# Order of products, lifted x and moved squares in a two-layer CIN tower

**Profiler page.** One profiled execution on the slowest core, in us unless ns is written; L12 is line 12 of the kernel. 1 busy time (PEld: TensorE's weight loads), 2 busy tenths in 40 slices (PEclk: granted clock), 3 DMA queues, 4 the chain that ended last, 5 costly groups with the idle time before them and its releaser, 6 DMA issues.

```text
span 2032.2 us, 28187 instructions
## 1 busy us (share of the span) xinstructions
PE 2006.1 (99%) x6984; PEld 1311.7 (65%) x6984; DVE 1951.0 (96%) x977; ACT 1703.4 (84%) x3095; POOL 1672.0 (82%) x828
## 2 busy tenths in 40 slices
PE   7899999999999999999999999999999999999999
PEld 3566666666666666666666666666666666666664
DVE  4999999999999999999999999999999999999991
ACT  3888888888888888888888888888888888888872
POOL 2788988988988988988988988988988988988850
PEclk9899999999999999999999999999999999999999
DMA  8877877877877777777777777777777778777740
GB/s 202 185 160 160 174 168 162 173 168 160 174 167 164 170 166 165 172 166 166 171 166 166 171 166 165 171 166 165 169 168 166 169 167 166 168 166 169 167 94 0
DMA packets 122274, 330.19 MB, mean 162 GB/s; under 512 B 25873, under 2 KB 42417, under 8 KB 122258
## 3 DMA queue, kind: packets, MB, share of 16 engines
q1 hardware_dynamic: 112370, 318.96, 72.6%
q0 software_dynamic: 8192, 8.40, 2.1%
q10 hardware_dynamic: 1696, 2.64, 0.4%
HBM read 313.12 MB, written 16.78 MB: 162 GB/s over the span
## 4 chain that ended last, share of the span: by engine, by line
PE 98%; ACT 1%; DMA 1%; issue 0%; SPq 0%; POOL 0%; DVE 0%; DVEq 0%; POOLq 0%
PE acc L598 95%; PE acc L587 1%; PE h_a L672 1%; PE acc L672 1%; PE h_b L672 1%; DMA front<-x_twice 0%; ACT acc L730 0%; ACT h_b L711 0%; ACT high L692 0%; POOL gath L305 0%; DMA ids_sb<-in_ids 0%; DMA gath<-in_tables,rows_sb 0%; DMA x_twice<-gath 0%; ACT h_a L721 0%; PE acc L593 0%
## 5 line engine op out<-in xcount | busy, mean ns | idle before, releaser
L317 POOL TENSOR_TENSOR low<-cut,high 128x1024 fp32r<-128x1024 f32 x504 | 1193.9, 2402 | 240.2 <-PE acc L598 101.1
L692 ACT ACTIVATE high<-cut 128x2048 fp32r<-128x2048 f32 x378 | 725.3, 1919 | 153.5 <-DVE cut L479 139.6
L598 PE MATMUL acc<-whole,w_sb 128*128 128x512 f32 x1764 | 797.5, 592 | 0.0
L598 PE MATMUL acc<-high,w_high 128*128 128x512 f32 x1512 | 553.0, 447 | 10.0 <-ACT acc L730 8.5
L598 PEld LDWEIGHTS acc<-whole,w_sb 128*128 128x128 f32 x1764 | 333.2, 189 | 321.7 <-issue 302.0
L305 POOL DMA_INDIRECT gath<-in_tables,rows_sb x256 | 470.8, 1839 | 70.0 <-issue 63.2
L598 PE MATMUL acc<-high,w_low 128*128 128x512 f32 x1512 | 468.7, 391 | 0.0
L598 PE MATMUL acc<-low,w_high 128*128 128x512 f32 x1512 | 404.9, 390 | 0.0
L598 PEld LDWEIGHTS acc<-high,w_high 128*128 128x128 f32 x1512 | 280.8, 189 | 167.4 <-issue 113.2
L479 DVE TENSOR_TENSOR cut<-x,front 128x2048 f32<-128x2048 f32 x126 | 321.0, 2548 | 4.9 <-DMA front<-x_twice 4.9
L598 PEld LDWEIGHTS acc<-high,w_low 128*128 128x128 f32 x1512 | 284.5, 188 | 63.3
(11 more groups left out here) (62 smaller groups left out, 1176.0 us busy)
## 6 DMA issues: line engine op xcount, KB each, us to landing
front<-x_twice SPq DMA_DIRECT2D x504, 256.0 KB, 6.0
back<-x_twice SPq DMA_DIRECT2D x252, 512.0 KB, 8.4
x<-x_twice SPq DMA_DIRECT2D x252, 128.0 KB, 2.6
x_twice<-gath SPq DMA_DIRECT2D x256, 64.0 KB, 1.6
gath<-in_tables,rows_sb POOLq DMA_INDIRECT x256, 6.9
back<-x_twice SPq DMA_DIRECT2D x8, 256.0 KB, 9.5
front<-x_twice ACTq DMA_DIRECT2D x8, 128.0 KB, 5.8
front<-x_twice SPq DMA_DIRECT2D x8, 128.0 KB, 7.1
```

The source lines that it names most:

```text
L317: op = pool.tensor_tensor(l[:, e, :], made(c, unit)[:, e, :], h[:, e, :].bitcast(f32), ALU.subtract)
L598: last = pe.matmul(acc[:, cols], w, x[:, cols], start=start, stop=stop)
L692: act.activation(h[:, 0:n, :], made(c, unit)[:, 0:n, :], ACT.Copy).then_inc(high_made, 1)
```

**Starting point.**

| what | value |
|---|---|
| time, median of 3 runs | 2036.17 us |
| time of the profiled execution | 2034.08 us |
| its span | 2032.2 us |
| TensorE busy | 2006.1 us (99%) |
| VectorE busy | 1951.0 us (96%) |
| ScalarE busy | 1703.4 us (84%) |
| GpSimd busy | 1672.0 us (82%) |
| granted clock of TensorE, mean | 0.997 |
| low of the squares on VectorE (L516), mean of one | 1217 ns |
| VectorE's largest wait inside its products (L479) | 4.9 us in all |

**Task.**

```python
e = jnp.stack([tbl_f[ids[:, f]] for f in range(32)], axis=1)   # (1024, 32, 64)
x0 = h = e
for i in range(2):
    z = jnp.einsum('bhd,bmd->bhmd', h, x0).reshape(batch, H * 32, 64)
    out = jax.nn.relu(jnp.einsum('bcd,oc->bod', z, Ws[i]) + bs[i][None, :, None])
    # layer 0: the first 64 rows of out are the next h, the other 64 go to the result
    # layer 1: all 128 rows go to the result
z = jnp.sum(jnp.concatenate(finals, axis=1), axis=-1)          # (1024, 192)
h = relu(concatenate([z, dense_ctx], axis=1) @ W_top1 + b_top1)
y = relu(h @ W_top2 + b_top2) @ W_top3
```

**Patch.** Layer 1 makes its products of b first and then those of a; TensorE uses them in an order of its own. The first tile of `("a", 1)` is now split too, with its low on VectorE (14 split tiles instead of 13). ScalarE copies x4 into `h_a` before layer 0 of a chunk, and the two layer 0 products read it there. The squares are taken from the gathered rows, in their layout (128x256), their low is made by GpSimd between its lows of `("b", 1)` and `("b", 2)`, and twelve DMAs bring the parts to `squares_parts`. The output of layer 1 is rectified in place in PSUM and summed from there.

```diff
-L1 = [("b", 0), ("a", 0), ("b", 1), ("a", 1), ("b", 2), ("b", 3), ("a", 2), ("a", 3)]
+L1 = [("b", 0), ("b", 1), ("b", 2), ("b", 3), ("a", 0), ("a", 1), ("a", 2), ("a", 3)]
+L1_USES = [("b", 0), ("b", 3), ("b", 1), ("a", 0), ("b", 2), ("a", 1), ("a", 2), ("a", 3)]
-DVE_LOWS = {("a", 2): 2, ("a", 3): 1, ("l0", 0): 2}
+DVE_LOWS = {("a", 1): 1, ("a", 2): 2, ("a", 3): 1, ("l0", 0): 2}
...
 # GpSimd
+            def low_squares(c):
+                pool.wait_ge(squares_made, number(c))
+                pool.tensor_tensor(squares_low[:, :], squares_full[:, :], squares_high[:, :].bitcast(f32),
+                                   ALU.subtract).then_inc(squares_low_made, 1)
...
                 low_part(c, ("b", 1))
+                if exists(ahead(c)):
+                    low_squares(ahead(c))
                 low_part(c, ("b", 2))
...
 # SyncE
+                    move_squares(ahead(c))
...
 # VectorE
-                x = x4 if kind == "l0" else h_a if kind == "a" else h_b
+                x = h_b if kind == "b" else h_a if kind == "a" or is_lifted(c) else x4
...
             def step(c):
                 product(c, ("b", 0))
-                product(c, ("a", 0))
+                sums1(before(c))
                 product(c, ("b", 1))
-                product(c, ("a", 1))
-                sums1(before(c))
                 product(c, ("b", 2))
                 product(c, ("b", 3))
+                product(c, ("a", 0))
+                product(c, ("a", 1))
                 product(c, ("a", 2))
                 product(c, ("a", 3))
+                low_part(c, ("a", 1))
+                low_part(c, ("a", 2))
                 if exists(ahead(c)):
                     product(ahead(c), ("l0", 0))
-                low_part(c, ("a", 2))
-                if exists(ahead(c)):
                     product(ahead(c), ("l0", 1))
-                    low_squares(ahead(c))
                 low_part(c, ("a", 3))
                 if exists(ahead(c)):
                     low_part(ahead(c), ("l0", 0))
...
 # TensorE
             def layer1(c):
-                pe.wait_ge(acc1_free, number(c))
-                for unit in L1:
-                    use(c, unit, acc1, start=unit == L1[0], stop=unit == L1[-1])
+                pe.wait_ge(summed1, number(c))
+                for unit in L1_USES:
+                    use(c, unit, acc1, start=unit == L1_USES[0], stop=unit == L1_USES[-1])
...
 # ScalarE
+            def lift(c):
+                act.wait_ge(x4_in, number(c) * (16 * GROUPS))
+                act.wait_ge(unit_made, count(pairs, c, ("a", 3), back=2))
+                act.activation(h_a[:, :], x4[:, :], ACT.Copy).then_inc(lifted, 1)
...
             def step(c):
+                relu_out1(before(c))
                 high_part(c, ("b", 0))
-                relu_out1(before(c))
                 high_part(c, ("b", 1))
+                high_part(c, ("b", 2))
                 if exists(ahead(c)):
-                    act.wait_ge(summed1, number(c))
                     square(ahead(c))
-                high_part(c, ("b", 2))
-                if exists(after(c)):
-                    sums0(after(c), 0, SUMS_EARLY)
-                high_part(c, ("a", 2))
                 if exists(after(c)):
                     spread_b(after(c))
+                high_part(c, ("a", 1))
+                high_part(c, ("a", 2))
                 high_part(c, ("a", 3))
                 if exists(ahead(c)):
+                    lift(ahead(c))
+                if exists(after(c)):
+                    sums0(after(c))
+                if exists(ahead(c)):
                     high_part(ahead(c), ("l0", 0))
+                    high_part(ahead(c), ("l0", 1))
                 if exists(after(c)):
                     spread_a(after(c))
-                if exists(ahead(c)):
-                    high_part(ahead(c), ("l0", 1))
-                if exists(after(c)):
-                    sums0(after(c), SUMS_EARLY, CHUNK)
```

More of the change, by code:

```diff
@@ L31 @@
 CUT = [(u, e) for u in SPLIT if u[0] != "l0" for e in range(SPLIT[u])]
-SUMS_EARLY = 4
+LIFTED = 3
 HALVES0 = 2
@@ L35 @@
 FIRST = [(h, ("l0", j)) for h in range(HALVES0) for j in range(2)]
-FIRST += [(h, u) for us in (L1[:4], L1[4:]) for h in range(HALVES0) for u in us]
+FIRST += [(h, (k, j)) for h in range(HALVES0) for j in (0, 1) for k in "ba"]
+FIRST_FRONT = len(FIRST)
+FIRST += [(h, (k, j)) for h in range(HALVES0) for k in "ba" for j in (2, 3)]
 FIRST_SLOTS = 6
@@ L41 @@
 PARTS = 3
+SINGLES = 2
+SQUARE_MOVES = 3 * GROUPS
 BANK = 512
@@ L77, in dlrm_tower @@
         low = [sb(f"low{r}", [128, PAIR, COLS], f32r) for r in range(PARTS)]
[L78 to L81, removed]
+        high_one = [sb(f"high_one{r}", [128, 1, COLS], f32r) for r in range(SINGLES)]
+        low_one = [sb(f"low_one{r}", [128, 1, COLS], f32r) for r in range(SINGLES)]
+        squares = cut[RING_CUT - 1][0:FIELDS, 1, :]
+        squares_full = sb("squares_full", [128, PER_GROUP * DIM])
+        squares_high = sb("squares_high", [128, PER_GROUP * DIM], f32r)
+        squares_low = sb("squares_low", [128, PER_GROUP * DIM], f32r)
         squares_parts = sb("squares_parts", [3 * FIELDS, COLS], f32r)
-        w0_sq_sb = sb("w0_sq_sb", [FIELDS, OUTS])
         w0_sq_parts = sb("w0_sq_parts", [3 * FIELDS, OUTS], f32r)
@@ L99, in dlrm_tower @@
         w1_stage = stage[:, FULL0:FULL0 + STAGED, :]
-        assert FULL0 + STAGED <= PAIR * COLS // OUTS
+        w0_sq_sb = stage[0:FIELDS, FULL0 + STAGED, :]
+        assert FULL0 + STAGED < PAIR * COLS // OUTS
         assert BATCH == COLS and T1 // 128 <= BACK and T2 // 128 + 2 <= FRONT
@@ L147, in dlrm_tower @@
         squares_low_made = sem("squares_low_made")
+        squares_in = sem("squares_in")
         unit_used = sem("unit_used")
         acc0_free = sem("acc0_free")
-        acc1_free = sem("acc1_free")
+        relu1_made = sem("relu1_made")
         summed1 = sem("summed1")
@@ L153, in dlrm_tower @@
         h_b_ready = sem("h_b_ready")
+        lifted = sem("lifted")
         top_ready = sem("top_ready")
@@ L183, in dlrm_tower @@
         for k in range(1, CHUNKS):
-            order += [(k, u) for u in L1]
+            order += [(k, u) for u in L1_USES]
             order += [(k + 2, u) for u in L0] if k + 2 < CHUNKS else []
-        pairs = [x for x in order if x[1] != "squares"]
+        pairs = [(n, u) for n in (1, 2) for u in L0 if u != "squares"]
+        for k in range(1, CHUNKS):
+            pairs += [(k, u) for u in L1]
+            pairs += [(k + 2, u) for u in L0 if u != "squares"] if k + 2 < CHUNKS else []
         whole_units = [x for x in pairs if SPLIT.get(x[1]) != PAIR]
@@ L204, in place, with is_lifted @@
             return at % n, (k - units[at - n][0], units[at - n][1]) if at >= n else None
+        def is_lifted(c):
+            return not isinstance(c[0], int) or number(c) >= LIFTED
         def first(h, unit):
@@ L231, in parts @@
                 return high[r], low[r], last
-            _, last = place(single_units, 1, c, unit)
-            return high_one, low_one, last
+            r, last = place(single_units, SINGLES, c, unit)
+            return high_one[r], low_one[r], last
         def cut_weights(unit):
@@ L301, in gather @@
                         pool.wait_ge(stored[p], (c[0] + p - 1) * (16 * GROUPS))
+                    if not (isinstance(c[0], int) and c == (1, 0)):
+                        pool.wait_ge(squares_made, number(c) - 2)
                 pool.wait_ge(rows_ready, number(c) + 1)
@@ L322, in _ @@
                 gather((n // 2, n % 2))
+            def low_squares(c):
+                pool.wait_ge(squares_made, number(c))
+                pool.tensor_tensor(squares_low[:, :], squares_full[:, :], squares_high[:, :].bitcast(f32),
+                                   ALU.subtract).then_inc(squares_low_made, 1)
             rows((1, 1))
+            low_squares((0, 1))
             low_part((0, 1), ("l0", 1))
             gather((1, 1))
+            low_squares((1, 0))
             pool.wait_ge(dve_low_made, count(dve_lows, (1, 0), ("l0", 0)))
@@ L375, in load_x4, with move_squares @@
                 for g in range(GROUPS):
-                    sp.dma_start(x4[g * FIELDS:(g + 1) * FIELDS, :], x[0:FIELDS, :]).then_inc(x4_in, 16)
+                    sp.dma_start(x4[g * FIELDS:(g + 1) * FIELDS, :], x[FIELDS:2 * FIELDS, :]).then_inc(x4_in, 16)
+            def move_squares(c):
+                sp.wait_ge(squares_low_made, number(c))
+                if not is_one(c):
+                    sp.wait_ge(unit_used, count(order, c, "squares", 1))
+                w = PER_GROUP * DIM
+                for n, part in enumerate((squares_high, squares_high, squares_low)):
+                    for g in range(GROUPS):
+                        sp.dma_start(squares_parts[n * FIELDS:(n + 1) * FIELDS, g * w:(g + 1) * w].bitcast(f32),
+                                     part[g * FIELDS:(g + 1) * FIELDS, :].bitcast(f32)).then_inc(squares_in, 16)
             def wait_stored(c):
@@ L391, in _ @@
```

(87 more changed lines are left out.)

**Outcome.** Run time went up by 3.2%.

The changed kernel took 2101.91 us (median of 4 runs, 2097.39 to 2107.44) against 2036.79 us for the kernel before in the same comparison: a ratio of 1.0323 (95% interval 1.031 to 1.0336), 65 us slower. The profiled execution has a span of 2105.6 us. VectorE is busy for 91% of it (96% before), GpSimd for 75% (82% before), TensorE for 97% (99% before).

The account below looks back on a forecast made before the run. The prediction took VectorE, held up by GpSimd's lows, to bound the kernel: a step of 30.54 + 0.6 - 0.1 = about 31.0 us, 0.45 us more over some 61 steps, or 27 us, giving 2063 us (range 2042 to 2082).

Parts of the forecast that it names:

- the loop of GpSimd and VectorE alone: VectorE's products and GpSimd's lows set the step, which grows from 30.54 to about 31.0 us.
- the rest of the change lies beside it: One f32 tile less on TensorE and the new ScalarE order were put beside the GpSimd and VectorE loop.
- The direction: The whole kernel was forecast slower with chance 0.78, within 0.2% 0.08, faster 0.14.
- a VectorE operation with two SBUF operands cannot run beside a GpSimd low: In the VectorE loop, such an operation lasts longer by the overlap less about 0.13 us.
- reading x from PSUM would spare the layer 0 product this: At the layer 0 product, removes a wait of 0.55 us a step; alone that would give 30.0 us.
- the low of ("a", 1) would stand in its place and wait longer: On VectorE, 18.7 us after the step's first product, this low waits 1.2 us instead of 0.55.
- GpSimd's run ended 20.0 us into the step: GpSimd's lows end at 20.0 us, from a 0.34 us start, 19.4 us until 187.29, and 0.6 us added.
- a forecast of 31.0: Step of the GpSimd and VectorE loop: 30.54 + 0.6 - 0.1 = about 31.0 us.
- the forecast 2063: Whole kernel's time in us: 0.45 us more a step over some 61 steps, 27 us.
- a wait of 1.2 us at 18.7 us into the step: On VectorE, the low of ("a", 1) waits until GpSimd's lows end at 20.0 us.

**Why the prediction was wrong in its size.**

**Main cause.** Of the 65 us, 35.5 us come from the small DMAs that bring the parts of the squares to TensorE's layout, twelve a chunk of 32 KB each. They stand in SyncE's queue between the loads of `front` and those of `back`, so that `back` lands only after VectorE wants it. With one move instead of twelve, and all else as in the change, the kernel took 2066.37 us instead of 2101.91, and VectorE no longer waited for `back`. The twelve take 7.5 us to issue (0.59 us each), but that is not the delay: meanwhile the DMA engines were still busy, for the most part with the loads of `front`, and no stretch of 0.8 us from there until `back` had landed shows them under 80% busy. With the moves `back` went out 5.3 us later behind its last reader, and in the median landed 8.8 us after its issue instead of 11.5; by estimate it came 2.6 us later a step. Whether this is the place in the queue or the time of the moves on the DMA engines was not separated. The Trainium skill, in "DMA: Bandwidth & Descriptors", section "Rules for kernel authors", advises to coalesce small transfers, since "under 64 KB you're paying mostly overhead". For the issue the trace agrees: each load of `back`, 512 KB, occupied SyncE's queue for 0.32 us, each 32 KB move for 0.59 us. On the DMA engines it shows little of this: in the three us in which the moves ran (1053 to 1056) they carried 176 to 205 GB/s, against 211 with the loads of `front` just before.

**The step of the prediction that failed** is the one that set the result down to the loop of GpSimd and VectorE alone and said that the rest of the change lies beside it. It gave the moves of the squares no price at all, and they cost 35.5 us. The new product order made the place tight on both sides. Before, ("b", 2) was the sixth VectorE operation of a step (9.9 us after its start in the timeline of before, 167.91 to 177.83), and the loads of `front` went out after the second and fourth products. After, ("b", 2) is the fourth operation (5.5 us without waits), and those loads go out after the fifth and sixth products. So `back` is wanted 4.4 us earlier in the step, while the loads of `front` and, behind them, the squares come into the queue shortly before its loads. The semaphores that SyncE waits on, beside the new order of products, show this order in the kernel itself.

**The direction held, and the mechanism named for it showed once the moves were gone.** The prediction said that a VectorE operation with two SBUF operands cannot run beside a GpSimd low, that reading x from PSUM would spare the layer 0 product this, and that the low of ("a", 1) would stand in its place and wait longer, since GpSimd also makes the low of the squares. GpSimd's run ended 20.0 us into the step, as forecast. With one move of the squares, where only a wait of 0.39 us for the sums stood ahead of it, the low of ("a", 1) was stretched to 1.94 us and the step was 30.99 us, against a forecast of 31.0; that kernel's 2066.37 us is near the forecast 2063. Shortening GpSimd's low of the squares as well took 15.2 us off that. The Trainium skill, in "SBUF — State Buffer", section "SBUF: two separate sides", calls the port pair shared by VectorE and GpSimd an exclusive lock, also for a VectorE operation with two SBUF inputs against a GpSimd operation that reads SBUF. The trace agrees: with one move, the low issued at 1026.08 ran 0.73 us longer than its 1.21 us, with GpSimd ending 0.86 us after its issue.

**The size of the wait was off.** The prediction gave the low of ("a", 1) a wait of 1.2 us at 18.7 us into the step. In the changed kernel it is not stretched at all, because VectorE is already held back ahead of it: by the sums, which wait for ScalarE (0.57 us in the step shown), and by `back` (0.79 us). These waits did not add to the forecast one but took its place and went beyond it: 20.26 us into the step instead of 19.9, and in the mean 31.51 us a step instead of 31.0. The wait for the sums comes from their new place right behind the first product: ScalarE rectifies from 1030.92 on, just after TensorE's last product of layer 1 ended at 1030.88. The prediction called TensorE and the ScalarE order beside the loop; this wait runs through both. By itself this wait decided little in the changed kernel: with the sums moved behind the next product the kernel took 2094.72 us, and the wait for `back` grew from 48.5 to 87.3 us instead. With the loads of `back` ahead of the squares the same move of the sums took off 80.2 us (2183.57 to 2103.38).

**A first explanation fell.** That the fault was only the order in SyncE's queue did not hold. With `back` ahead of the squares the kernel took 2183.57 us: TensorE then waited for the squares (91.6 us), and its mean granted clock fell from 0.993 to 0.969.

**Accounts.** 35.5 us for the moves, 15.2 us for GpSimd's low of the squares, and about 16 us that the kernel with one move and the shortened low still has over the kernel before. How the last is split between the wait for the sums, with TensorE behind it, and GpSimd's run was not tested.

**What to carry to other kernels.**

When work moves to a cheaper layout, price the moves that bring it back: count the DMAs, and look at what stands behind them in the same queue and when that is wanted. Their issue time alone is not the price when the DMA engines are still busy with what was issued before: here 7.5 us of issue made, by estimate, 2.6 us of delay. When products are reordered, redraw each load between the last reader of its buffer and its first consumer; a load with several us of slack can lose it on both ends. Where an engine shows two waits in a row, removing one may only lengthen the other; take away the cause of the later one first.

**What was not expected of the hardware.**

A pause of 2.63 us of TensorE, in the kernel with `back` loaded first, was followed by 3.4 us at a granted clock of 0.52, in which pairs of fp32r matmuls took 1.05 us instead of 0.62. A late transfer thus cost TensorE twice: 2.63 us in the wait and, by an estimate from the granted clock (3.4 us at 0.52), some 1.6 us after it. A move of 32 KB within SBUF also took SyncE's queue longer to issue than a load of 512 KB from DRAM (0.59 against 0.32 us).
